# Eight products that nobody reads, in two of four quads of a linear-attention scan, written into the bonus bank

## The chip, the cores and the metric

The kernel runs on one core of a Trainium2 chip. The metric is the device time of one execution in microseconds (us); smaller is better. TensorE (PE) multiplies, VectorE (DVE), ScalarE (ACT) and GpSimd (POOL) do the elementwise work, and SyncE (SP) starts the transfers.

## What is computed

Four layers follow one another on x (4 sequences of 512 tokens, 512 features) with a context of 1024 tokens: two cross-attention layers with a feed-forward part, one grouped cross-attention layer, and last a time-mixing layer. The change lies in the last one, whose core is a scan over the tokens, per head of 16 x 16 state:

```
r, k, v = (xr @ Wr.T), (xk @ Wk.T), (xv @ Wv.T)      # w is the decay, u the bonus
def step(s, rkvw):
    a = k_t[..., :, None] * v_t[..., None, :]
    out = jnp.einsum('bhi,bhij->bhj', r_t, u * a + s)
    s = a + w_t[..., :, None] * s
    return (s, out)
_, out = jax.lax.scan(step, s0, rkvw)
```

Behind the scan come a norm per head, a gate, `Wo`, a second layer norm and a small feed-forward part.

## The kernel before

The last layer is the function `time_mix`. It goes over the four sequences b = 0 to 3. The scan of a sequence runs in 16 quads (4 feature tiles of 128 rows, 4 quads each); this text counts all of them from 0 to 63, quad 16b + q. A quad holds four scans of 128 rows by 512 tokens:

- PE spreads v over the rows (`spread_quad`, L1813 and L1816, into the four banks `wide`). The operands there are fp32 rounded to fp32r, and each product takes a strip of 32 rows of the array.
- DVE multiplies by k (L2218), and runs the four scans (L2230, `TENSOR_TENSOR_SCAN`).
- POOL multiplies each state by r (L2103, `mix_y`).
- PE sums over the rows of a head (`gather_quad`, L1825, into the bank `got`, which collects four quads). POOL may start on quad n only when quad n - 1 is gathered (`pool.wait_ge(s_g, n)`), since it writes the same four buffers `y_j`.
- Once in four quads PE makes the bonus (`bonus_heads`, L1833, into the bank `extra`), which DVE takes in L2198 and hands back with the semaphore `s_bm`.

Between these every engine does side pieces: the projections of the next sequence, and the gates and the rest of the layer for this one and the one before. `Beside` hands them out by slot numbers written by hand: after the quad's own work `side.take(slot)` issues all pieces that are due. All engines work through their instructions in program order, and PE's loop over the quads is

```
for q in range(QUADS):
    if q:
        gather_quad(b, q - 1)
    if q + 1 < QUADS:
        spread_quad(b, q + 1)
    if q % 4 == 2:
        bonus_heads(FT * b + q // 4)
    side.take(4 * q + 3)
```

So the side pieces of quad n lie between the gather of quad n - 1 and the gather of quad n, and a delay in them delays the gather of quad n. PE's side pieces are L1687 (turning tiles), L1695 and L1703 (products with the large weights), L1711 and L1713 (low-rank mix), L1725, L1740, L1746, L1773, L1778 and L1783.

Of the kernel before, what the change touches and what calls it, by code (L numbers as in the profile page):

```python
# [16 lines left out]
FT = D // P  # L17
# [1532 lines left out]
def time_mix(nc, dram, spill, out):  # L1550
# [14 lines left out]
    with ExitStack() as ctx:  # L1565
        def sb(what, shape, dt=F32):
            return ctx.enter_context(nc.sbuf_tensor(f"mix_{what}", shape, dt))

        def sem(what):
            return ctx.enter_context(nc.semaphore(f"mix_{what}"))  # L1570
# [3 lines left out]
        extra = ctx.enter_context(nc.psum_tensor("mix_extra", [P, T], F32))  # L1574
# [3 lines left out]
        spread = sb("spread", [P, 4, P], F32R)  # L1578
# [43 lines left out]
        s_ru, s_ruk, s_bh, s_bm, s_og = (sem(n) for n in ("ru_ready", "ruk_ready", "bonus_summed", "bonus_ready", "og_ready"))  # L1622
# [41 lines left out]
        def _(pe):  # L1664
# [97 lines left out]
            def gates(b):  # L1762
                for o, slot in enumerate((1, 5, 6, 10)):
                    yield slot
                    pe.wait_ge(s_mix, FT * (5 * b + 5))
                    feature_major("g", b, o, mixed[0])
# [36 lines left out]
            def spread_quad(b, q):  # L1803

                m, n = FT * b + q // 4, QUADS * b + q
                if q % 4 == 0:
                    pe.wait_ge(s_vhi, m + 1)
                    pe.wait_ge(s_vlo, m + 1)
                for jj in range(4):
                    if n:  # L1810
                        pe.wait_ge(s_a, 4 * (n - 1) + jj + 1)
                    row = slice(32 * jj, 32 * jj + 32)
                    pe.matmul(wide[jj][:, :], spread[row, q % 4, :], v_hi[row, :], start=True, stop=False, tile_position=(32 * jj, 0))  # L1813
                for jj in range(4):
                    row = slice(32 * jj, 32 * jj + 32)
                    pe.matmul(wide[jj][:, :], spread[row, q % 4, :], v_lo[row, :], start=False, stop=True, tile_position=(32 * jj, 0)).then_inc(s_sp, 1)  # L1816

            def gather_quad(b, q):

                m, n = FT * b + q // 4, QUADS * b + q  # L1820
                pe.wait_ge(s_y, 4 * n + 4)
                if q % 4 == 0 and m:
                    pe.wait_ge(s_og, m)
                for jj in range(4):
                    last = pe.matmul(got[32 * jj:32 * jj + 32, :], gather[:, q % 4, :], y_j[jj][:, :], start=(q % 4 == 0), stop=(q % 4 == 3),  # L1825
                                     tile_position=(0, 32 * jj), skip_group_check=True)
                last.then_inc(s_g, 1)

            def bonus_heads(m):
                pe.wait_ge(s_ruk, m + 1)  # L1830
                if m:
                    pe.wait_ge(s_bm, m)
                pe.matmul(extra[:, :], heads[:, :], ruk[:, :], start=True, stop=True).then_inc(s_bh, 1)  # L1833

            pe.wait_ge(s_const, CONSTS * 16)
            pe.wait_ge(s_spread, 1)
            Beside(projections(0)).take(END)
            for b in range(B):
                side = Beside(gates(b), *([rest(b - 1)] if b else []), *([projections(b + 1)] if b + 1 < B else []))
                spread_quad(b, 0)  # L1840
# [5 lines that stand above are left out]
                    if q % 4 == 2:  # L1846
                        bonus_heads(FT * b + q // 4)
                    side.take(4 * q + 3)
                gather_quad(b, QUADS - 1)
                side.take(END)  # L1850
            Beside(rest(B - 1)).take(END)
# [477 lines left out]
```

## Time and profile before

| | |
|---|---|
| median of 3 runs | 5229.22 us (5223.06 to 5231.47) |
| the profiled execution | 5236.78 us |
| its span, first to last instruction | 5235.0 us |
| mean granted TensorE clock over the span | 0.904 |
| the four scans together | 4097 us to 5129 us of the span |
| granted clock there | 0.78 |

The profile is of one execution. A share of busy time says how long an engine had an instruction under way. The granted clock is a share of full speed: 1.00 is 2.4 GHz and 0.50 is 1.2 GHz, and a value between them is a mean over a stretch that holds both. A matmul of fp32 operands stands in the trace as two instructions, one of fp32r operands as one. Matmul records overlap at their ends, so what a run of them costs is read from start to start.

### The profile page before, as it was taken

How to read it: one execution, taken by the hardware profiler on the slowest of the kernel's cores; microseconds unless marked ns; L12 is line 12 of the kernel's file. 1: busy time of each engine (PE TensorE's matmuls, PEld its weight loads, DVE VectorE, ACT ScalarE, POOL GpSimd, SP SyncE). 2: the span in 40 equal slices, each digit the busy share in tenths (PEclk: the TensorE clock that was granted, in tenths of full speed). 3: DMA queues.
4: the chain of work that ended last, by engine and by line, in shares of the span. 5: the costliest groups of instructions: out<-in, count | busy, mean ns of one | idle time of the engine just before them, and what ended most of it. 6: DMA issues, size and time to landing. Idle time of an engine off the chain costs nothing. (4 is left out here: it accounts for less than half of the span.)

```text
span 5235.0 us, 74778 instructions
## 1 busy us (share of the span) xinstructions
PE 4460.4 (85%) x27968; PEld 2789.1 (53%) x27968; DVE 3078.0 (59%) x4439; ACT 2359.4 (45%) x3645; POOL 2117.0 (40%) x1783
## 2 busy tenths in 40 slices
PE   8997799969995999969997999999985777878866
PEld 7886344427874444348875777777762222323222
DVE  2113577725543777635536888888863565566682
ACT  2112377742222677722236888888851112222121
POOL 1102477755324577644431000000032564665572
PEclk9998799989997999989998999999996767888878
DMA  5442333312223333122223111111112100010101
GB/s 205 161 149 101 112 98 97 97 61 93 85 77 119 86 101 99 57 85 89 92 81 99 31 51 31 51 30 31 27 54 77 40 17 32 33 48 32 49 24 48
DMA packets 213151, 386.45 MB, mean 74 GB/s; under 512 B 34496, under 2 KB 78400, under 8 KB 205344
## 3 DMA queue, kind: packets, MB, share of 16 engines
q1 hardware_dynamic: 212768, 381.22, 22.3%
q8 instruction: 255, 4.18, 0.3%
q14 instruction: 128, 1.05, 0.1%
HBM read 278.33 MB, written 102.76 MB: 73 GB/s over the span
## 5 line engine op out<-in xcount | busy, mean ns | idle before, releaser
L730 DVE CUSTOM_DVE_ANT_0 at_unused<-at_score,at_mask 128x1024 f32<-128x1024 f32 x512 | 607.1, 1216 | 294.5 <-PE at_score L556 237.1
L711 ACT ACTIVATE at_probs_t<-at_flat,at_key_bias 128x512 f32<-128x512 f32 x1024 | 649.3, 685 | 265.1 <-PE at_flat L574 255.2
L642 POOL TENSOR_TENSOR at_pair<-at_probs_t 128x512 f32<-128x512 f32 x512 | 642.0, 1286 | 162.4 <-ACT at_probs_t L711 151.7
L1037 DVE CUSTOM_DVE_ANT_0 at_probs<-at_score,at_mask 128x1024 f32<-128x1024 f32 x512 | 617.6, 1221 | 109.7 <-PE at_score L888 83.6
L903 PE MATMUL at_half<-at_ident,at_probs 128*128 128x128 f32 x4096 | 571.0, 284 | 58.4 <-issue 44.3
L996 ACT ACTIVATE at_probs<-at_probs,at_low 128x1024 f32<-128x1024 f32 x512 | 594.1, 1161 | 0.2 <-DVE at_low L1037 0.2
L903 PEld LDWEIGHTS at_half<-at_ident,at_probs 128*128 128x128 f32 x4096 | 454.5, 144 | 186.6 <-DVE at_probs_t L1027 93.1
L2103 POOL TENSOR_TENSOR mix_y<-mix_r_t,mix_state 128x512 f32<-128x512 f32 x256 | 409.7, 1615 | 345.1 <-PE mix_got L1825 215.5
L574 PE MATMUL at_flat<-at_q_st,at_k_st 128*128 128x512 f32 x1024 | 422.2, 454 | 31.9 <-ACT at_probs_t L711 18.1
L992 ACT COPY at_probs_t<-at_half 128x512 f32<-128x512 f32 x608 | 348.4, 590 | 167.6 <-PE at_half L903 159.8
L2230 DVE TENSOR_TENSOR_SCAN mix_state<-mix_w_t,mix_s,mix_a 128x512 f32<-128x512 f32 x256 | 403.1, 1618 | 4.6 <-POOL mix_y L2103 4.6
L981 POOL COPY at_v<-at_v_all 128x128 f32<-128x128 f32 x32 | 9.4, 296 | 976.7 <-PE at_head_out L918 976.7
L1695 PE MATMUL mix_bank<-mix_mixed,mix_w_big 128*128 128x512 f32 x640 | 333.6, 681 | 52.2 <-POOL mix_mixed L2058 19.0
L556 PE MATMUL at_score<-at_k_st,at_q_st 128*128 128x512 f32 x1024 | 316.5, 426 | 70.5 <-ACT at_ident_r L694 45.9
L574 PEld LDWEIGHTS at_flat<-at_q_st,at_k_st 128*128 128x128 f32 x1024 | 173.1, 188 | 380.7 <-ACT at_probs_t L711 225.0
L1027 DVE COPY at_probs_t<-at_half 128x512 f32<-128x512 f32 x416 | 286.3, 688 | 90.5 <-PE at_half L903 88.9
L1295 ACT ACTIVATE ff_hid<-ff_half,ff_vec 128x512 f32<-128x512 f32 x128 | 88.4, 691 | 523.8 <-PE ff_half L40 523.8
L2004 ACT ACTIVATE mix_state<-mix_s 128x1 f32<-128x1 f32 x256 | 50.8, 201 | 529.9 <-POOL mix_y L2103 529.8
L918 PE MATMUL at_head_out<-at_probs_t,at_v 128*32 128x128 f32 x8192 | 278.9, 277 | 0.0
L556 PEld LDWEIGHTS at_score<-at_k_st,at_q_st 128*128 128x128 f32 x1024 | 197.5, 200 | 151.3 <-DMA at_key_u<-in_mask_t 46.7
L583 PE MATMUL at_head_out<-at_probs_t,at_v 128*32 128x512 f32 x2048 | 274.4, 608 | 0.0
L1695 PEld LDWEIGHTS mix_bank<-mix_mixed,mix_w_big 128*128 128x128 f32 x640 | 137.6, 221 | 250.9 <-issue 218.8
(250 smaller groups left out, 8549.9 us busy)
## 6 DMA issues: line engine op xcount, KB each, us to landing
at_k_st<-spill_k SPq DMA_DIRECT2D x384, 128.0 KB, 2.6
at_q_st<-spill_q SPq DMA_DIRECT2D x576, 64.0 KB, 2.2
ff_w_fc<-in_w_fc SPq DMA_DIRECT2D x128, 256.0 KB, 2.7
ff_w_pr<-in_w_pr SPq DMA_DIRECT2D x128, 256.0 KB, 2.9
mix_w_big<-in_m_big SPq DMA_DIRECT2D x32, 1024.0 KB, 4.5
spill_k<-kv_k_hi SPq DMA_DIRECT2D x72, 256.0 KB, 2.0
spill_k<-kv_k_lo SPq DMA_DIRECT2D x72, 256.0 KB, 2.3
spill_v<-kv_v_st SPq DMA_DIRECT2D x72, 256.0 KB, 2.0
```

Source lines behind the costliest of these rows:

```text
L556: last = pe.matmul(buffer(n, t)[:, 512 * s:512 * s + 512], q_st[n % 3][:, j, qt * P:qt * P + P], k_st[n % 3][:, j, 512 * s:512 * s + 512], ...
L574: pe.matmul(flat[j % 2][:, :], k_st[n % 3][:, j, kt * P:kt * P + P], q_st[n % 3][:, j, :], start=True, stop=True).then_inc(s_flat, 1)
L642: last = pool.tensor_tensor(pair[(4 * n + kp) % 3][:, j, :], probs_t[2 * kp % 4][:, j, :], probs_t[(2 * kp + 1) % 4][:, j, :], ALU.add)
L711: act.activation(probs_t[k % 4][:, j, :], flat[j % 2][:, :], ACT.Exp, bias=key_bias[:, col:col + 1], scale=-1.0).then_inc(s_exp, 1)
L730: dve.tensor_tensor_reduce(out=unused[t % 2][:, :], in0=buffer(n, t)[:, :], in1=mask[b % 2][:, :], scale=1.0, scalar=3.0e38, op0=ALU.add, ...
L903: last = pe.transpose(half[s][:, c * P:c * P + P], probs[t % RING][:, (4 * s + c) * P:(4 * s + c + 1) * P], ident[:, :])
L992: act.copy(probs_t[t // HPG % 2][:, t % HPG, 4 * s:4 * s + 4, :].rearrange("p a b -> p (a b)"), half[s][:, :]).then_inc(s_pta, 1)
L996: act.activation(probs[t % RING][:, :], probs[t % RING][:, :], ACT.Exp, bias=low[m % 2][:, t:t + 1], scale=-1.0).then_inc(s_exp, 1)
L1037: dve.tensor_tensor_reduce(out=probs[t % RING][:, :], in0=score[:, t % 2, :], in1=mask[b % 2][:, t // HPG, :], scale=1.0, scalar=3.0e38, o ...
L1695: last = pe.matmul(dst[:, :], w[:, ft, o * P:o * P + P], x[:, ft, :], start=(ft == 0), stop=(ft == FT - 1))
L2103: pool.tensor_tensor(y_j[jj][:, :], r[:, ft, :], state[jj][:, 0:T], ALU.mult).then_inc(s_y, 1)
L2230: dve.tensor_tensor_scan(state[jj][:, 1:T + 1], t["w"][:, ft, :], a_j[jj][:, :], s0[:, b, ft, j:j + 1], ALU.mult, ALU.add).then_inc(s_st, 1)
```

## The change

In the quads with q % 4 of 0 and 1, behind the side pieces and so just ahead of that quad's gather, PE makes eight products of the constant `spread` with itself into `extra`. They are 128 rows by 128 columns by 512 tokens in fp32r, and nothing reads what they write. They raise no semaphore and wait only on `s_bm`, that DVE has taken the last bonus out of the bank.

```
+            def keep_busy(m):
+
+                if m:
+                    pe.wait_ge(s_bm, m)
+                for _ in range(8):
+                    pe.matmul(extra[:, :], spread[:, 0, :], spread[:, :, :].rearrange("p j m -> p (j m)"), start=True, stop=True)
+
             pe.wait_ge(s_const, CONSTS * 16)
...
                     if q % 4 == 2:
                         bonus_heads(FT * b + q // 4)
                     side.take(4 * q + 3)
+                    if q % 4 < 2:
+                        keep_busy(FT * b + q // 4)
                 gather_quad(b, QUADS - 1)
```

There are 32 such places with 256 products in all. Three stretches show what now stands in PE's row. The first is that of quad 16, the first of sequence 1, behind a mean over the heads (L1773) and a piece of the gate (L1695):

```order
 L1773 MATMUL mix_bank<-mix_v_t,mix_heads_out 128x512 x4
 L1695 MATMUL mix_bank<-mix_mixed,mix_w_big 128x512 x4
+L1840 MATMUL mix_extra<-mix_spread 128x512 x8
 L1825 MATMUL mix_got<-mix_y,mix_gather 32x512 x4
 L1813 MATMUL mix_wide<-mix_v_hi,mix_spread 128x512 x4
```

The gather of quad 16 (L1825) and the spreads of quad 18 now stand behind eight products more. The next two are quads 40 and 41 of sequence 2, on PE again, behind the decay's second product (L1746) and two pieces of v (L1695):

```order
 L1740 MATMUL mix_bank<-mix_mixed,mix_w_td 64x512 x4
 L1746 MATMUL mix_bank<-mix_lora_two,mix_w_two 128x512 x4
+L1840 MATMUL mix_extra<-mix_spread 128x512 x8
 L1825 MATMUL mix_got<-mix_y,mix_gather 32x512 x4
 L1813 MATMUL mix_wide<-mix_v_hi,mix_spread 128x512 x4
 L1816 MATMUL mix_wide<-mix_v_lo,mix_spread 128x512 x4
 L1695 MATMUL mix_bank<-mix_mixed,mix_w_big 128x512 x8
+L1840 MATMUL mix_extra<-mix_spread 128x512 x8
 L1825 MATMUL mix_got<-mix_y,mix_gather 32x512 x4
 L1813 MATMUL mix_wide<-mix_v_hi,mix_spread 128x512 x4
```

Both gathers there stand behind the new products. The last is quad 56 of sequence 3, where PE has no side piece at all, and behind it quad 57:

```order
 L1813 MATMUL mix_wide<-mix_v_hi,mix_spread 128x512 x4
 L1816 MATMUL mix_wide<-mix_v_lo,mix_spread 128x512 x4
+L1840 MATMUL mix_extra<-mix_spread 128x512 x8
 L1825 MATMUL mix_got<-mix_y,mix_gather 32x512 x4
 L1813 MATMUL mix_wide<-mix_v_hi,mix_spread 128x512 x4
 L1816 MATMUL mix_wide<-mix_v_lo,mix_spread 128x512 x4
 L1695 MATMUL mix_bank<-mix_mixed,mix_w_big 128x512 x8
+L1840 MATMUL mix_extra<-mix_spread 128x512 x8
 L1825 MATMUL mix_got<-mix_y,mix_gather 32x512 x4
```

In quad 56 the products follow the spreads directly. On the other engines no instruction moves; lines below the new function are numbered 7 or 9 higher.

## Rows read from the trace of the kernel before

**Rows 1.** The page, part 2: 40 slices of the span, busy tenths and granted clock
```profile
PE   8997799969995999969997999999985777878866
PEclk9998799989997999989998999999996767888878
```

**Rows 2.** Windows over the scans, each engine's busy time, then clock, DMA share, GB/s
```profile
core 0: us, PE busy (x) PEld busy (x) DVE busy (x) ACT busy (x) POOL busy (x), PEclk, DMA share, GB/s
4097.00:5129.00 1032.00, 772.73 (x2242) 285.05 (x2243) 694.17 (x736) 221.76 (x525) 631.19 (x426) 0.78 0.09 32
```

**Rows 3.** Waits within the scans: us in total, times, longest
```profile
POOL mix_y L2103 <- PE mix_got L1825: 215.5, 35, 13.8
PE mix_got L1825 <- POOL mix_y L2103: 109.7, 18, 13.9
```

**Rows 4.** Timeline of PE at the first layer's projections, fp32r products of 128 rows
```profile
17.18 0.63 PE L40 MATMUL kv_bank<-kv_c_hi,kv_w_lo 128*128 128x512 f32 x1
...
20.59 0.63 PE L39 MATMUL kv_bank<-kv_c_lo,kv_w_hi 128*128 128x512 f32 x1
...
21.91 0.39 PE L40 MATMUL kv_bank<-kv_c_hi,kv_w_lo 128*128 128x512 f32 x1
...
23.74 0.39 PE L39 MATMUL kv_bank<-kv_c_lo,kv_w_hi 128*128 128x512 f32 x1
```

**Rows 5.** Timeline around the gather of quad 16, PE, then POOL
```profile
4349.59 5.33 PE L1695 MATMUL mix_bank<-mix_mixed,mix_w_big 128*128 128x512 f32 x8 [2.51 <-DVE mix_r_t L2165]
4354.85 1.06 PE L1825 MATMUL mix_got<-mix_y,mix_gather 128*32 128x512 f32 x8
...
4356.03 1.53 POOL L2103 TENSOR_TENSOR mix_y<-mix_r_t,mix_state 128x512 f32<-128x512 f32 x1 [4.59 <-PE mix_got L1825]
```

**Rows 6.** Timeline of PE around the gathers of quads 40 and 41
```profile
4790.62 3.78 PE L1746 MATMUL mix_bank<-mix_lora_two,mix_w_two 64*128 64x512 f32 x4 [7.71 <-ACT mix_w_t L1893]
4794.33 1.93 PE L1825 MATMUL mix_got<-mix_y,mix_gather 128*32 128x512 f32 x8
4796.20 0.80 PE L1813 MATMUL mix_wide<-mix_v_hi,mix_spread 32*128 32x512 f32 x4
...
4797.35 8.47 PE L1695 MATMUL mix_bank<-mix_mixed,mix_w_big 128*128 128x512 f32 x16
4808.34 1.06 PE L1825 MATMUL mix_got<-mix_y,mix_gather 128*32 128x512 f32 x8 [2.51 <-POOL mix_y L2103]
4809.33 0.50 PE L1813 MATMUL mix_wide<-mix_v_hi,mix_spread 32*128 32x512 f32 x4
```

**Rows 7.** Timeline behind the gather of quad 17, PE, then DVE and POOL
```profile
4365.75 1.07 PE L1825 MATMUL mix_got<-mix_y,mix_gather 128*32 128x512 f32 x8
...
4374.29 1.97 PE L1687 MATMUL mix_bank<-mix_ident,mix_xn_a 128*128 128x128 f32 x8 [3.82 <-ACT mix_xa_a L1893]
...
4367.69 6.72 DVE L2230 TENSOR_TENSOR_SCAN mix_state<-mix_w_t,mix_s,mix_a 128x512 f32<-128x512 f32 x4
...
4369.10 6.38 POOL L2103 TENSOR_TENSOR mix_y<-mix_r_t,mix_state 128x512 f32<-128x512 f32 x3 [4.63 <-issue]
```

**Rows 8.** Timeline of PE, gathers that wait for POOL: quads 0, 9, 56, 60 and 61
```profile
4110.36 1.77 PE L1825 MATMUL mix_got<-mix_y,mix_gather 128*32 128x512 f32 x8 [1.97 <-POOL mix_y L2103]
...
4237.51 1.08 PE L1825 MATMUL mix_got<-mix_y,mix_gather 128*32 128x512 f32 x4 [4.88 <-POOL mix_y L2103]
...
5039.77 1.93 PE L1825 MATMUL mix_got<-mix_y,mix_gather 128*32 128x512 f32 x8 [13.88 <-POOL mix_y L2103]
...
5091.02 1.93 PE L1825 MATMUL mix_got<-mix_y,mix_gather 128*32 128x512 f32 x8 [9.14 <-POOL mix_y L2103]
...
5101.08 1.06 PE L1825 MATMUL mix_got<-mix_y,mix_gather 128*32 128x512 f32 x8 [1.87 <-POOL mix_y L2103]
```

**Rows 9.** Windows over two stretches at the lower clock, columns as in Rows 2
```profile
4397.00:4418.00 21.00, 7.57 (x22) 2.69 (x23) 11.93 (x10) 1.63 (x6) 19.31 (x14) 0.51 0.00 1
4732.00:4759.00 27.00, 22.08 (x38) 7.20 (x38) 17.92 (x26) 1.12 (x4) 12.67 (x10) 0.50 0.02 9
```

## The prediction

> **What bounds the kernel now.** I read the page first, then windows over the scans, the waits there, and the timeline of PE around single gathers. The page shows PE busy for seven tenths or more of most slices, and the one long stretch with a lower granted clock is the last quarter, the time-mixing layer [rows 1]. Its four scans take 1032 us with a mean clock of 0.78: so 0.44 of it, 454 us, ran at 1.2 GHz and the rest at 2.4 GHz. PE is busy for 773 us of it, POOL for 631 and DVE for 694 [rows 2]. No engine is full; what counts is who waits for whom at the gather. POOL waited for PE's gather 35 times, 215.5 us in all, and PE's gather for POOL 18 times, 109.7 us [rows 3]. There are 64 gathers, so in 46 of them PE came from its side pieces without a pause for POOL and the gather was made as soon as its turn came; the next quad's first `mix_y` starts at its end. For most quads PE's row is therefore the path, and the place just ahead of the gather, where the change puts its products, is the worst place for cover.
>
> **What the change adds.** It removes and moves nothing. It adds 256 products of fp32r in 32 places, and a wait on `s_bm` that never holds: the bonus it asks for was taken by DVE ahead of the scans of the quad whose gather PE has just made. Writing `extra` early costs DVE nothing for the same reason.
>
> **The price of eight.** The trace has the same shape and type in the first layer. At half clock eight of them take from 17.18 to 20.59, 3.41 us; at full clock from 21.91 to 23.74, 1.83 us [rows 4]. Those rows use changing weights and the new ones always the same; I take them as equal. The Trainium skill's page "TensorE: Matmul & The Clock Gate", section "Back-to-back issue gap", gives 512 columns / 2.4 GHz + 2.5 ns, an estimate of 216 ns for one or 1.73 us for eight, where this trace has 229 ns for one; by the page the sum below would be 1 us smaller (eleven places by 0.1 us).
>
> **The 32 places, one by one.** I looked up for each what stands ahead of its gather, what clock it had, and when the next `mix_y` began.
> - Nine gathers waited for POOL anyway, and the products lie in that wait: quad 0 (1.97 us idle), 9 (4.88), 56 (13.88), 60 (9.14), 61 (1.87) [rows 8], 41 (2.51) [rows 6], 25, 53 and 57, where for the last two part of the cover is POOL's own late start behind the gather. Cost 0. If that cover were gone they would cost 9 x 1.83 = 16.5 us or somewhat more.
> - Three (quads 17, 33, 49) are covered by DVE: the gather of quad 17 ends at 4366.82, but `mix_y` starts only at 4369.10, since the scan it reads began on DVE at 4367.69. That leaves 2.28 us, more than 1.83, and PE itself next waits 3.82 us for ACT, which follows POOL [rows 7]. Cost 0. In quads 4 and 32 the same cover is about 1.2 us, and 0.6 us is left in each: 1.2 us together.
> - Eleven stand at full clock with no cover: quads 1, 12, 16, 20, 28, 29, 36, 44, 45, 48, 52. In quad 16 the gather follows L1695 without a gap and POOL, idle for 4.59 us, starts 0.1 us behind its end [rows 5]. What the gather is late, POOL is late, the states' columns and DVE's next scans are late, and PE's later side pieces, which wait for DVE, ACT and POOL pieces of the same quads, are late too. Cost 11 x 1.83 = 20.1 us.
> - Seven stand at half clock with no cover: quads 5, 8, 13, 21, 24, 37, 40. In quad 40 PE comes from L1746, gathers in 1.93 us where a gather at full clock takes 1.06, and spreads in 0.80 where it takes 0.50 [rows 6]. Cost 7 x 3.41 = 23.9 us.
>
> Together 45.2 us. The scans are followed by a tail that starts from the last gather, so a delay in them reaches the end whole.
>
> **What the clock gives back.** Rows show both directions. In quad 40 the clock was low while PE waited for ACT and made four products of 64 rows, and rose only within L1695: its 16 instructions took 8.47 us where the full clock needs less [rows 6]. The seven places at half clock are followed by work of 5 to 6 us at half clock (gather, two spreads, and a bonus or the first instructions of a side piece). If eight dense products lift the clock before that work, about 2.5 to 3 us of it come back, at each. Whether they do I can't read from before; I take about half, 1.6 us, so 11 us for the seven, and 2 us more where quads 0 and 9 keep or gain the clock. In the other places there is nothing to keep: the stretches at low clock begin in waits elsewhere. From 4397 to 4418 PE was busy 7.6 of 21 us, around the gather of quad 19, where no products are put; from 4732 to 4759 it fell inside the side piece of quad 37, ahead of that quad's products, with PE busy 22 of 27 us on products of few rows [rows 9].
>
> **Sum.** 45.2 - 13 = 32 us. The profiled execution took 5236.8 us, span 5235.0; it would become 5269. It lies 7.6 us above the median of the runs, 5229.2, so the predicted median is 5229.2 + 32 = 5261 us, 0.6% slower.
>
> **Bounds.** If all 32 were uncovered and at half clock it would be 109 us, which the nine idle gathers exclude. Nothing given back and quads 4, 32, 53 and 57 charged in full gives 45.2 + 6 = 51 us, 5280. If two thirds of the eleven at full clock find cover that I did not see, and the seven give back the whole 2.5 to 3 us, it is 45 - 13 - 21 = 11 us, 5240.
>
> **Rivals.**
> - *The clock holds and the kernel gets faster.* After a low stretch a quad pays about 0.9 us on the gather, 0.5 on spreads, 1 on a bonus and 1.7 on four instructions of L1695 at half clock, some 4 us. With 45 us spent it decides from 11 quads regained; if 17 quads were regained it would be 70 us back, net 25 faster, 5204; half of that is 5217. For it: 454 us at half clock. Against it: the long pauses (up to 13.88 us, rows 8) stand where eight products cover 1.83 us of them, or in quads with q % 4 of 2 and 3 that get none. Chance 0.09. The page of the Trainium skill named above has this rule too, in its section "HAM oscillation — how this bites in real kernels": pauses throttle the array, and feeding it avoids that. By that rule the kernel would get faster; this trace agrees only in that the clock falls behind pauses.
> - *Covered.* The engines' rows are coupled with slack of some us in many quads (POOL waited without PE, DVE's scans run up to a quad ahead). If what PE loses is mostly taken from waits of its own, behind ACT and DVE, the cost is 0 to 10 us: about 5234. For it: PE idle 259 us of the scans (1032 - 773). Against it: most of those waits end on work that itself starts from a gather. Chance 0.15.
> - *Nothing comes back.* The clock rises too late, or the longer row shifts other pieces into low stretches: 51 us or more, 5280 to 5295. Chance 0.2.
> - Forecast, 5245 to 5275: chance 0.56.
>
> **How the numbers follow.** A measurement of this kernel can tell about 0.2%, 10 us. Faster by more than that: the first rival, 0.09. Within it: most of the second, 0.13. Slower: 0.78. For 8 in 10 I leave out the faster rival and the far end of the third: 5232 to 5288 us.
>
> **What the profile after would show.** L1840 (the new products) starts 0.23 us apart at full clock and 0.43 at half, 256 of them, 59 to 75 us in all. Scans of about 1064 us; granted clock there up from 0.78 to 0.81 at most 0.84; PE's waits for POOL at the gather down by some 17 us from 109.7, and POOL's for PE up from 215.5 by some 30. The tail unchanged. Quads 16, 28, 29, 44 and 45 longer by 1.8 us each.
>
> **What would make it wrong.** A scan clock of 0.88 or more means that the first rival was right. L1840 closer together than 0.22 us, or the waits L1711 <- DVE and L1687 <- ACT shorter by what PE was delayed, would mean the second.

## The result, and the profile after

| | before | with the change |
|---|---|---|
| median | 5230.35 us (5223.06 to 5236.3, 4 runs) | 5266.66 us (5261.63 to 5269.6, 4 runs) |
| ratio, 95% interval | | 1.0069 [1.0052, 1.0087] |
| profiled execution, span | 5236.78 us, 5235.0 us | 5266.23 us, 5264.3 us |
| mean granted clock over the span | 0.904 | 0.91 |

The change makes the kernel 36 us slower. 5261 us was forecast, 32 us over the median of that time.

The granted clock in the page of the changed kernel (40 slices of the span) stands against [rows 1]:

```profile
PEclk9998799989997999989998999999987777878878
```

The last quarter has the higher digits of the granted clock here. The windows over the scans, first spread to last gather, with busy time of each engine, clock, DMA share and GB/s:

```profile
core 0: us, PE busy (x) PEld busy (x) DVE busy (x) ACT busy (x) POOL busy (x), PEclk, DMA share, GB/s
4093.90:5158.60 1064.70, 819.45 (x2497) 330.08 (x2497) 687.34 (x735) 221.36 (x525) 622.02 (x425) 0.80 0.09 31
5158.60:5257.60 99.00, 75.32 (x168) 32.21 (x168) 23.54 (x35) 25.05 (x36) 20.17 (x16) 0.84 0.13 45
```

Counted in the same way, the scans of before took 1030.5 us (4097.3 to 5127.8) with a clock of 0.782, so they are 34.1 us longer now at 0.804. The tail behind them, up to PE's last instruction, went from 100.4 to 99.0 us, and the scans began 3.4 us earlier: together 34.1 - 1.4 - 3.4 = 29.3 us, the two spans' difference. All of the loss lies in the scans. What lies ahead of them is the same in every kernel of this text and still differs: over the eleven profiles the first spread starts between 4086.8 and 4106.1 us. So a kernel is judged by its median here, and a profile tells where the time lies. The waits within them, in us, times and longest, as in [rows 3]:

```profile
POOL mix_y L2112 <- PE mix_got L1825: 279.6, 41, 14.6
PE mix_got L1825 <- POOL mix_y L2112: 96.8, 16, 11.0
```

PE waits 13 us less for POOL at the gather, and POOL 64 us more for PE.

From here on the length of a quad is the time from the end of the gather before to the end of its own, read off PE's timeline. These are the changes against before, in us:

| places | as the prediction sorted them | change |
|---|---|---|
| 1, 12, 16, 20, 28, 29, 36, 44, 45, 48, 52 | full clock, uncovered: 20.1 | 2.0, 2.3, 1.9, 1.8, 1.9, 0.6, 2.0, 2.1, 0.7, 1.8, 1.6: 18.7 |
| 5, 8, 13, 21, 24, 37, 40 | half clock, uncovered: 23.9 | 1.9, 3.4, 1.8, 2.5, 3.7, 2.5, 3.7: 19.5 |
| 6, 9, 14, 22, 25, 38, 41 (9, 25 and 41 hold products too, in waits for POOL) | the quads behind those seven | -2.1, -0.2, -0.3, -1.3, -0.8, -1.2, -0.8: -6.7 |
| 17/18, 33/34, 49/50 | covered by DVE: 0 | +1.6/-2.5, -0.1/-2.3, +1.0/-1.8: -4.1 |
| 4, 32 | 0.6 each | 1.2, 3.3: 4.5 |
| 0, 53/54, 56, 57, 60, 61 | in waits for POOL: 0 | -1.2, +1.4/-1.9, 0, 0, 0, 0: -1.7 |
| 2/3, 42, 43 | nothing | +2.1/-3.1, 1.9, 1.3: 2.2 |
| the others | nothing | 1.7 |

One profile stands behind each of these numbers, and an unchanged quad can move by 1 to 2 us between profiles. Quad 62, which has no product in any kernel, is 1.6 us longer in six of the ten other profiles and unchanged in four. In the last kernel of this text (`e9_behind`), whose first product stands in quad 21, quads 2, 3 and 6 already differ by +1.7, -1.4 and -1.3. So the entries for 2/3 and 6 may owe little to the products.

Quad 16 can be followed in PE's timeline of the changed kernel, against [rows 5]:

```profile
4354.59 5.37 PE L1695 MATMUL mix_bank<-mix_mixed,mix_w_big 128*128 128x512 f32 x8 [2.37 <-DVE mix_r_t L2174]
4359.40 2.40 PE L1840 MATMUL mix_extra<-mix_spread 128*128 128x512 f32 x8
4361.73 1.06 PE L1825 MATMUL mix_got<-mix_y,mix_gather 128*32 128x512 f32 x8
```

From L1695 to the gather it was 5.26 us and is 7.14 now: eight products at full clock cost 1.88 us. The strip (the run of eight) is itself 2.33 us long, from its first start to the gather's, but 0.45 us of that is time in which its predecessor was still running. Quad 40 shows the half clock, and quad 41 what follows, against [rows 6]:

```profile
4809.84 3.78 PE L1746 MATMUL mix_bank<-mix_lora_two,mix_w_two 64*128 64x512 f32 x4 [7.71 <-ACT mix_w_t L1902]
4813.55 3.78 PE L1840 MATMUL mix_extra<-mix_spread 128*128 128x512 f32 x8
4817.26 1.91 PE L1825 MATMUL mix_got<-mix_y,mix_gather 128*32 128x512 f32 x8
4819.09 0.51 PE L1813 MATMUL mix_wide<-mix_v_hi,mix_spread 32*128 32x512 f32 x4
...
4819.76 7.13 PE L1695 MATMUL mix_bank<-mix_mixed,mix_w_big 128*128 128x512 f32 x16
4826.33 2.40 PE L1840 MATMUL mix_extra<-mix_spread 128*128 128x512 f32 x8
4830.40 1.06 PE L1825 MATMUL mix_got<-mix_y,mix_gather 128*32 128x512 f32 x8 [1.67 <-POOL mix_y L2112]
```

Here the strip costs 3.71 us, with nothing overlapped. The clock comes up behind it, as was hoped: the spreads start 0.34 us apart where they took 0.59, and L1695 takes 7.13 us where it took 8.47. But PE then stands at the next gather and waits for POOL. L1695 ends 7.80 us after the first spread starts, 1.8 us sooner than before (9.62), and quad 41 is only 0.8 us shorter. The clock's part in those 0.8 us shows only beside a kernel without products in quad 41, which is the second experiment.

### The profile page after: what moved, and what is told of

Its sections match the earlier page's. It is cut to its first block and busy times, and to the rows that moved or that the text cites. A ratio compares the mean times of both kernels' runs of the same rounds, so it can differ in the third digit from the quotient of the medians.

```text
span 5264.3 us, 75290 instructions
## 1 busy us (share of the span) xinstructions
PE 4503.4 (86%) x28224; PEld 2831.1 (54%) x28224; DVE 3071.6 (58%) x4439; ACT 2357.9 (45%) x3645; POOL 2107.8 (40%) x1783
## 5 line engine op out<-in xcount | busy, mean ns | idle before, releaser
L1695 PE MATMUL mix_bank<-mix_mixed,mix_w_big 128*128 128x512 f32 x640 | 332.7, 679 | 53.3 <-POOL mix_mixed L2067 23.9
L1695 PEld LDWEIGHTS mix_bank<-mix_mixed,mix_w_big 128*128 128x128 f32 x640 | 136.8, 220 | 250.4 <-issue 211.5
```

Source lines behind the costliest of these rows:

```text
L1695: last = pe.matmul(dst[:, :], w[:, ft, o * P:o * P + P], x[:, ft, :], start=(ft == 0), stop=(ft == FT - 1))
```

## The experiments

My theory: the change costs what its products take on PE's row where nothing covers them, and the rest comes back from slack and from the clock. The rivals were that the cost does not depend on the place, and that the clock pays for it.

### Only the covered places, only the uncovered ones

```diff
-                    if q % 4 < 2:
+                    if QUADS * b + q in (0, 9, 17, 25, 33, 41, 49, 53, 56, 57, 60, 61):
```

> The eight products only in the twelve places that the prediction called covered: quads 0, 9, 25, 41, 53, 56, 57, 60, 61 (gather waits for POOL) and 17, 33, 49 (POOL waits for DVE). Theory (a product costs its own time on PE's row where nothing covers it, and nothing where something does): 96 products for 0 to 2 us, less what the clock returns in the quads behind, which the trace after puts at 1 to 2 us each for 17, 33, 49, 53 and 25: 5222 to 5230 us, ratio 0.998 to 1.000. Rival (every place costs about the mean, 36 / 32 = 1.1 us): 13 us slower, 5243 us.

Measured: 5230.47 us (5224.81 to 5241.39, 12 runs), before 5234.51 (17 runs), ratio 0.9991 [0.9983, 1.0]. 96 products cost nothing. The profile shows it place by place. PE around quads 17 and 18 there, against [rows 7]:

```profile
4366.68 3.67 PE L1695 MATMUL mix_bank<-mix_mixed,mix_w_big 128*128 128x512 f32 x8 [0.74 <-ACT mix_w_t L1902]
4369.79 2.42 PE L1840 MATMUL mix_extra<-mix_spread 128*128 128x512 f32 x8
4372.14 1.07 PE L1825 MATMUL mix_got<-mix_y,mix_gather 128*32 128x512 f32 x8
...
4378.82 1.97 PE L1687 MATMUL mix_bank<-mix_ident,mix_xn_a 128*128 128x128 f32 x8 [3.02 <-ACT mix_xa_a L1902]
...
4395.80 1.07 PE L1825 MATMUL mix_got<-mix_y,mix_gather 128*32 128x512 f32 x8
```

and POOL at the same place:

```profile
4373.62 6.39 POOL L2112 TENSOR_TENSOR mix_y<-mix_r_t,mix_state 128x512 f32<-128x512 f32 x3 [4.64 <-PE mix_got L1825]
```

This profile runs 4.53 us later than before's at this place. Without that, the gather of quad 17 is 1.86 us later (4372.14 against 4365.75), `mix_y` starts where it did (4373.62 against 4369.10, 4.52), and so does the gather of quad 18 (4395.80 against 4391.27, 4.53). PE's wait for ACT ahead of L1687 shrank from 3.82 to 3.02 us, and the spreads of quad 19, which took 1.73 us before (4366.75 to 4368.48), take 0.66 and make up the rest. So quad 17 is longer by 1.9 and quad 18 shorter by 1.9. Quads 33/34 and 49/50 (+1.8/-1.8) and 53/54 (+1.4/-1.4) do the same; quad 57 keeps 0.6, and the scans are 0.6 us longer in all.

The other half of the change:

```diff
-                    if q % 4 < 2:
+                    if q % 4 < 2 and QUADS * b + q not in (0, 9, 17, 25, 33, 41, 49, 53, 56, 57, 60, 61):
```

> The eight products only in the other twenty places. Theory: nearly the whole cost of the change and a little more, since the places that gave time back are gone: 36 to 42 us slower than before, 5266 to 5272 us. Rival (even share): 20 x 1.1 = 23 us, 5253 us.

Measured: 5269.2 us (5264.03 to 5279.11, 6 runs), before 5234.51, ratio 1.0065 [1.0052, 1.0078], scans +37.6 us in the profile. These 20 places (the eighteen uncovered ones, and quads 4 and 32) carry the whole loss. The rival that the places don't matter is out.

This kernel also shows what the products in quads 25 and 41 do. They lie in a wait for POOL and cost nothing, and they keep the clock up. PE's gather of quad 41 without them:

```profile
4831.51 1.94 PE L1825 MATMUL mix_got<-mix_y,mix_gather 128*32 128x512 f32 x8 [3.46 <-POOL mix_y L2112]
```

It waits 3.46 us and then runs at half clock, 1.94 us; in the changed kernel it waits 1.67 us behind the products and takes 1.06. Quads 25 and 41 are as long as before here (0.0 each) and 0.8 us shorter in the changed kernel. So in both kernels POOL came about 0.85 us sooner, which is slack, and only the higher clock let PE keep it.

### Sixteen products in each place

```diff
-                for _ in range(8):
+                for _ in range(16):
```

> Sixteen products in all 32 places instead of eight. Theory: the eighteen uncovered places and quads 4 and 32 pay a second eight at 1.83 us, or up to 3.41 where the clock is still low: 37 to 50 us on top; the places with a cover near 2 us (quads 0, 25, 41, 57, 61, 17, 33, 49, 53) run out of it and pay 1 to 1.8 us each, 9 to 16 us; the long waits of 9, 56 and 60 still cover 3.7 us. Together 46 to 66 us over the changed kernel, 5313 to 5333 us. Rival (once eight have lifted the clock, the second eight come back as faster work behind them): under 30 us over it, below 5297.

Measured: 5306.55 us (5296.66 to 5310.72, 4 runs), ratio 1.0129 [1.0114, 1.0143]; scans +67.2 us, so 33 us over the change. This lies between the two, below my theory's range. The second eight cost 33 us in 32 places: where the first eight stood at half clock the second ones are mostly at full (quad 8 went from +3.4 to +4.7, 24 from +3.7 to +5.3, 40 from +3.7 to +5.2), at full clock they cost about 2 us more (quad 20 +1.8 to +4.1, 36 +2.0 to +3.9, 48 +1.8 to +3.7), and the quads behind give back a little more (22 -1.8 after -1.3, 38 -1.9 after -1.2). Not every place fits: quads 0 to 7 together are 0.5 us shorter than before with sixteen, and 0.9 us longer with eight. So in these profiles the uncovered places of quads 1 and 5 cost next to nothing that lasts.

### The same products on a quarter of the rows

If the clock had paid back a part, products that use 32 of the 128 rows should pay back less. They write the same bank with the same count.

```diff
-                    pe.matmul(extra[:, :], spread[:, 0, :], spread[:, :, :].rearrange("p j m -> p (j m)"), start=True, stop=True)
+                    pe.matmul(extra[:, :], spread[0:32, 0, :], spread[0:32, :, :].rearrange("p j m -> p (j m)"), start=True, stop=True, tile_position=(0, 0))
```

> Eight products in the same 32 places, with only 32 of the 128 rows of the array (the first strip of spread as both operands). Each should take as long on PE's row as a full one. Theory (part of the cost comes back because full products lift or hold the clock): strips lift it less, so the return seen behind the half-clock places (about 13 us in quads 6, 18, 22, 34, 38, 50, 54) goes and the products themselves stay at half clock longer: 10 to 20 us slower than the changed kernel, 5277 to 5287 us, granted clock in the scans below 0.80. Rival (the return is only slack in the row that takes up delay, the clock has no part): the same time as the changed kernel, 5262 to 5270.

Measured: 5270.92 us (5260.85 to 5277.26, 6 runs), before 5234.51, ratio 1.0067 [1.0053, 1.0081], the same as the change within the intervals: the rival's time, to 1 us, and not the 5277 to 5287 of the theory. The windows over the scans of this kernel:

```profile
4087.50:5157.40 1069.90, 834.89 (x2497) 332.91 (x2497) 684.70 (x735) 221.61 (x525) 620.70 (x425) 0.79 0.09 31
```

The scans are 39.4 us longer than before, the change's 34.1, and the clock (0.789 worked out from the same trace, before 0.782, the change 0.804) stayed low. Quad 21 and what follows it show both sides. First the changed kernel:

```profile
4452.84 3.78 PE L1840 MATMUL mix_extra<-mix_spread 128*128 128x512 f32 x8
4456.55 1.35 PE L1825 MATMUL mix_got<-mix_y,mix_gather 128*32 128x512 f32 x8
4457.83 0.50 PE L1813 MATMUL mix_wide<-mix_v_hi,mix_spread 32*128 32x512 f32 x4
...
4466.78 3.77 PE L1711 MATMUL mix_bank<-mix_lora,mix_w_maa 32*128 32x512 f32 x4 [5.25 <-DVE mix_mixed L2165]
```

then the one with 32 rows:

```profile
4442.11 4.40 PE L1840 MATMUL mix_extra<-mix_spread 32*128 32x512 f32 x8
4446.44 1.94 PE L1825 MATMUL mix_got<-mix_y,mix_gather 128*32 128x512 f32 x8
4448.30 0.80 PE L1813 MATMUL mix_wide<-mix_v_hi,mix_spread 32*128 32x512 f32 x4
...
4457.25 3.77 PE L1711 MATMUL mix_bank<-mix_lora,mix_w_maa 32*128 32x512 f32 x4 [4.05 <-DVE mix_mixed L2165]
```

The gather and the spread there stayed at half clock, 1.94 and 0.80 us, where full rows got 1.35 and 0.50. From the start of the gather to the start of L1711 it is 10.81 us, of them 4.05 in a wait for DVE, so PE came there after 6.76 us. With full rows it is 10.23 us, 5.25 of them waiting: PE came after 4.98. The clock brought PE there 1.8 us sooner, and the wait took 1.2 us of that. The quads behind give back the same with either: quad 22 -1.3 and -1.4, 38 -1.2 and -1.4, 25 and 41 -0.8 and -0.8, 18 -2.5 and -2.6. This looks like slack of waits alone, but it isn't a test with the clock left out: behind the 32 rows too the gathers of quads 25 and 41 ran at full clock (1.06 us), where they took 1.94 without any product.

Two places show the clock's return openly, quads 29 and 45, which cost 0.6 and 0.7 us with full rows and 2.5 and 2.6 with 32. PE in quad 29 before, with the change, and with 32 rows:

```profile
4581.15 5.62 PE L1703 MATMUL mix_bank<-mix_w_big,mix_r_t 128*128 128x512 f32 x8
4586.69 1.06 PE L1825 MATMUL mix_got<-mix_y,mix_gather 128*32 128x512 f32 x8
```

```profile
4594.34 5.08 PE L1703 MATMUL mix_bank<-mix_w_big,mix_r_t 128*128 128x512 f32 x8
4598.85 2.39 PE L1840 MATMUL mix_extra<-mix_spread 128*128 128x512 f32 x8
```

```profile
4585.11 6.54 PE L1703 MATMUL mix_bank<-mix_w_big,mix_r_t 128*128 128x512 f32 x8
4591.58 2.10 PE L1840 MATMUL mix_extra<-mix_spread 32*128 32x512 f32 x8
```

The same eight products of L1703 take 5.54 us from start to start before, 4.51 with full rows and 6.47 with 32. The strip in quad 29 costs its full time either way; what makes the quad cheap is that L1711 and L1703 ahead of it ran faster. These two quads are 3.8 of the 5.3 us between the two profiles. The medians do not tell those 5 us from nothing.

### Products only where PE waits

If only the place decides, products laid into PE's longest waits cost nothing and can show what the clock is worth. The first kernel has 308 of them (the sum of the numbers below; a number in the expectation that differs from it is a slip) ahead of gathers that wait, at most 44 in one place; `keep_busy` gets the count as a second argument.

```diff
-                    if q % 4 < 2:
-                        keep_busy(FT * b + q // 4)
+                    fill = {0: 6, 3: 30, 9: 10, 11: 16, 14: 8, 19: 38, 25: 8, 35: 38, 41: 8, 51: 16, 56: 44, 57: 4, 60: 34, 61: 6, 63: 42}.get(QUADS * b + q)
+                    if fill:
+                        keep_busy(FT * b + q // 4 + (q % 4 >= 2), fill)
```

> The same products, but placed by the trace of the kernel before: only ahead of the gathers that wait for POOL there, as many as fit into the wait (quad 3: 30, 9: 10, 11: 16, 14: 8, 19: 38, 35: 38, 56: 44, 60: 34, 63: 42 and some smaller ones, 352 in all). Theory (products in a wait cost nothing, and what the clock returns counts only where the next work lies on the path): the gathers of these quads take 1.06 instead of 1.93 us, for nine of them 0.9 us each, and a little on what follows: 8 to 15 us faster than before, 5219 to 5226, ratio 0.997 to 0.9985. Rival (slack takes up what the clock returns, as in quads 17 and 18 of the run with covered places only): no difference from before, within 3 us.

Measured: 5221.79 us (5218.7 to 5234.05, 11 runs), before 5233.6 (29 runs), ratio 0.9979 [0.997, 0.9987]. 12 us faster, within the 8 to 15 of the theory. Waits of PE over its scans:

```profile
PE mix_got L1825 <- POOL mix_y L2113: 33.8, 18, 8.9
```

109.7 us of waiting became 33.8 with as many waits. The scans are 4.7 us shorter, the tail 2.4, with a clock of 0.82 over the scans. That is 7.1 of the 12 us; the profiled execution is the slowest of the eleven, and where the rest lies it can't show. Quads 19, 35, 51 and 63 are about 0.75 us shorter each, as their gathers ran at full clock, while what quads 9, 56 and 60 gain (0.8 each) the next quad loses again (+0.8, +0.9, +0.9). In quad 3 the clock was down again by the gather (1.93 us). In quad 14 PE first waits 7.1 us for DVE to take the bonus, so the fill comes late, and the quad is 0.6 us longer.

The second kernel fills the waits inside side pieces: 18 products ahead of the first L1703 of the quads 20, 36 and 52, 28 between the halves of L1746 in quads 8, 24 and 40, 20 within L1711 of quad 5, and 74 in the tail (12, 18, 22 and 22).

```diff
                 for o in range(FT):
+                    if o == 2 and b:
+                        keep_busy(FT * (b - 1) + 2, 28)
...
+                    if qt == 0:
+                        keep_busy(*((FT * (b + 1) + 1, 18) if b + 1 < B else (FT * B, 12)))
...
+                if b == B - 1:
+                    keep_busy(FT * B, 22)
                 turn("c", b)
...
-                    if q % 4 < 2:
-                        keep_busy(FT * b + q // 4)
```

> The products in the long waits inside PE's side pieces instead: 18 ahead of the first L1703 of quads 20, 36 and 52 (wait of 7.4 us for POOL), 28 between the two halves of L1746 in quads 8, 24, 40 (7.7 us for ACT), 20 in the first low-rank mix of quad 5 (8.5 us), and 74 in four waits of the tail. Theory: behind these waits PE's row is the path. L1746, gather, spreads and L1695 of quads 8, 24, 40 give back some 4 us each, L1703 of quads 20, 36, 52 about 2 us, the tail 7 to 9 us (its L1783, L1687 and the first L1695 and L1703 at full clock): 20 to 28 us faster than before, 5202 to 5212, ratio 0.9945 to 0.996. Rival (the clock's return is taken up by waits): under 8 us faster.

Measured: 5230.78 us (5221.19 to 5235.48, 11 runs), ratio 0.9995 [0.9986, 1.0004]. My theory's 20 to 28 us did not come; the rival, under 8 us, did. PE in quads 40 and 41 of this kernel (L1750 is L1746 of before, L1852 the products, L1837 the gather), then the window over quad 40:

```profile
4771.00 6.64 PE L1852 MATMUL mix_extra<-mix_spread 128*128 128x512 f32 x28
4778.84 2.36 PE L1750 MATMUL mix_bank<-mix_lora_two,mix_w_two 64*128 64x512 f32 x4 [1.20 <-ACT mix_w_t L1912]
4781.13 1.85 PE L1837 MATMUL mix_got<-mix_y,mix_gather 128*32 128x512 f32 x8
...
4795.13 1.93 PE L1837 MATMUL mix_got<-mix_y,mix_gather 128*32 128x512 f32 x8 [3.64 <-POOL mix_y L2122]
```

```profile
4762.00:4781.13 19.13, 16.93 (x67) 8.39 (x65) 16.00 (x13) 9.17 (x18) 14.80 (x10) 1.00 0.11 46
```

The fill lies within the wait for ACT and the clock of quad 40 is 1.00 instead of 0.80. The second half of L1746 takes 2.29 us to the gather where it took 3.71. The quad is 1.4 us shorter; then the gather of quad 41 waits 3.64 us for POOL, where it waited 2.51 [rows 6], and behind the longer wait it runs at half clock, 1.93 us for 1.06. So 0.9 us is gone again. Quad 24 went from clock 0.71 to 0.95 and is 0.4 us shorter, quad 8 from 0.80 to 1.00 and is not shorter. In these scans (1.7 us longer than before at a clock of 0.802) the higher clock is worth next to nothing. The tail is another matter, 6.9 us shorter in a profile that is the fastest of its eleven runs. The third kernel, with both fills (26 in place of 18), shows it again.

> Both sets at once. Theory: the gains add, and holding the clock through the gather of quads 19 and 35 keeps it up for the L1703 behind: 30 to 40 us faster than before, 5190 to 5202, ratio 0.992 to 0.9945. Rival: no more than the better of the two alone.

Measured: 5220.76 us (5210.3 to 5237.27, 12 runs), ratio 0.9975 [0.9965, 0.9984] against before: 13 us faster than before, and by the two ratios (1.0069 / 0.9975) some 49 us faster than the change. It beats the kernel before and the change, but is no better than the first fill alone, and far from the 5190 to 5202 of my theory; the rival was right. Its windows over scans and tail, then PE's timeline in the tail:

```profile
4102.10:5127.80 1025.70, 865.47 (x2731) 372.88 (x2731) 700.69 (x735) 221.05 (x525) 638.18 (x425) 0.84 0.09 32
5127.80:5222.90 95.10, 88.89 (x242) 44.54 (x242) 23.63 (x35) 25.10 (x36) 20.18 (x16) 0.95 0.14 50
```

```profile
5149.37 13.89 PE L1703 MATMUL mix_bank<-mix_w_big,mix_g_t 128*128 128x512 f32 x32
```

and the same group before:

```profile
5150.66 16.17 PE L1703 MATMUL mix_bank<-mix_w_big,mix_g_t 128*128 128x512 f32 x32 [3.67 <-POOL mix_g_t L2065]
```

In the tail there is no scan to wait for, PE's long groups are the path, and a clock of 0.95 instead of 0.81 makes it 5.3 us shorter (6.9 in the second kernel). In the scans a clock of 0.844 instead of 0.782, over 1026 us, makes 4.8. These are two profiles; the medians give 13 us for scans and tail together.

### Ahead of the gather or behind it

In quads 20 and 36 the time from the start of one gather to the start of the next grew by 3.5 us, twice the price of eight. Before the change, products of 32 columns of L1725 and of the gather alternate there, and the new ones come between. Was that a cost of its own, or had it been carried in from earlier quads? One kernel has the eight ahead of the gather in these two quads alone, the other has them behind it, ahead of the spreads.

```diff
-                    if q % 4 < 2:
+                    if QUADS * b + q in (20, 36):
                         keep_busy(FT * b + q // 4)
```

> Eight products only in quads 20 and 36, ahead of the gather as in the change. In the changed kernel these two quads grew by 3.5 and 3.6 us and not by 1.83. Theory: in the kernel before, the gather's products of 32 columns run interleaved with the last L1725 of 32 columns (starts of 4428.29 and 4428.32); eight products between them end that. Each of the two quads grows by 3.5 us here too, 7 us in all. Rival: the growth comes from delays carried in from earlier quads; here each grows by 1.83 to 2.1 us.

```diff
                         gather_quad(b, q - 1)
+                        if QUADS * b + q in (21, 37):
+                            keep_busy(FT * b + q // 4)
...
-                    if q % 4 < 2:
-                        keep_busy(FT * b + q // 4)
```

> The same eight products directly behind the gathers of quads 20 and 36, ahead of the next spread, so that the gather can interleave as before. Theory: quads 20 and 36 unchanged, quads 21 and 37 longer by 1.8 to 2.1 us each (PE's row; POOL is not delayed, so perhaps less), under 4.2 us in all. Rival: as much as with the products ahead of the gather.

Measured, one run each: 5255.66 and 5234.69 us, before 5240.04. Single runs of before alone spread over 20 us, so only the profiles count. Before, the gather is spread over the end of L1725 (PE's timeline):

```profile
4422.59 5.86 PE L1725 MATMUL mix_bank<-mix_mixed,mix_w_maa 128*128 128x512 f32 x13
4427.86 0.62 PE L1825 MATMUL mix_got<-mix_y,mix_gather 128*32 128x512 f32 x2
4428.29 0.59 PE L1725 MATMUL mix_bank<-mix_mixed,mix_w_maa 128*32 128x512 f32 x1
4428.32 0.60 PE L1825 MATMUL mix_got<-mix_y,mix_gather 128*32 128x512 f32 x2
...
4430.53 0.51 PE L1813 MATMUL mix_wide<-mix_v_hi,mix_spread 32*128 32x512 f32 x4
```

With the eight ahead, in the first of the two kernels, it starts late and is short:

```profile
4431.29 7.15 PE L1725 MATMUL mix_bank<-mix_mixed,mix_w_maa 128*128 128x512 f32 x16
4438.37 2.10 PE L1840 MATMUL mix_extra<-mix_spread 128*128 128x512 f32 x8
4440.40 1.06 PE L1825 MATMUL mix_got<-mix_y,mix_gather 128*32 128x512 f32 x8
4441.39 0.51 PE L1813 MATMUL mix_wide<-mix_v_hi,mix_spread 32*128 32x512 f32 x4
```

From start to start quad 20 grew by 3.8 us and quad 36 by 3.9, with nothing ahead to carry in, so the theory's growth came and the rival is out. But most of it is a matter of where the count begins. Before, the gather starts early and is spread over 2.73 us; now it takes 1.06. From end to end quad 20 is 2.2 us longer and quad 36 2.3, little over the price of eight. The next two quads give 1.5 and 1.4 back. Behind the gather, as the theory had it, the eight cost 0.1 in quads 20 and 36, 0.9 and 1.1 in 21 and 37, and 0.5 comes back in each of 22 and 38. Both kernels keep under 1 us per place at this spot. Their scans are longer by 10.0 and 6.2 us all the same, by steps in later quads with no new products: 1.4 us in quad 32 of both, 2.6 and 2.5 in quad 42, 1.5 and 1.6 in quad 44. These steps lie in PE's own work at a lower clock. L1695 in quad 32, before and in the second kernel:

```profile
4640.68 3.67 PE L1695 MATMUL mix_bank<-mix_mixed,mix_w_big 128*128 128x512 f32 x8 [2.98 <-DVE mix_r_t L2165]
```

```profile
4631.37 5.06 PE L1695 MATMUL mix_bank<-mix_mixed,mix_w_big 128*128 128x512 f32 x8 [2.77 <-DVE mix_r_t L2174]
```

The changed kernel has the same there (5.13 us), and in quad 42 its gather takes 1.94 us where it took 1.06. Why the clock is lower there stays open: with one profile of each I can't tell a consequence of the delay from the spread between executions.

## Why the prediction was right, and where it was off

- **The path and the place.** Right. "The place just ahead of the gather is the worst place for cover": the 18 uncovered places, with quads 4 and 32, give 1.0065, the 12 covered ones 0.9991.
- **The price of eight.** 1.83 us at full clock measured 1.86 to 1.88. At half clock 3.41 measured 3.71, from the strip's start to the gather's. [Rows 4] give the starts within one run, 0.43 us apart, and inside the strip they are 0.43 apart too; the 0.3 us more lie at its two ends, 0.59 from the first product to the second and 0.56 from the last to the gather. The seventh place, quad 13, met both clocks and took 2.9 us. The whole of L1840, start to next start, is 83 us in 32 strips, over the 59 to 75 foreseen: six strips take the 3.71 us, and of most at full clock 0.45 us lies over the predecessor.
- **Eleven at full clock**: 20.1 forecast, 18.7 measured. Quads 29 and 45 cost 0.6 and 0.7, as the clock was higher ahead of their strips; the sum had nothing for that. The others cost 1.6 to 2.3.
- **Seven at half clock**: 23.9 gross, 19.5 measured, and 6.7 of it given back in the quads behind.
- **Three covered by DVE**: 0 was right, and the covered kernel shows the mechanism to 0.01 us. In the changed kernel these pairs even gained 4.1 us, slack that was there once other quads ran late: in the kernel with the 20 other places they gain 3.7 with no product in them.
- **Quads 4 and 32**: 1.2 us forecast, 4.5 measured; mis-sized. In quad 32 the cover was not there, and L1695 ahead of the strip ran partly at half clock (5.13 us for 3.67). Quads 2, 42 and 43 got 2.1, 1.9 and 1.3 us that the sum did not have; in 42 and 43 it is PE's own work at a lower clock. This is the third rival's "shifts other pieces into low stretches", on a small scale.
- **What comes back.** This is the weak step: "If eight dense products lift the clock before that work, about 2.5 to 3 us of it come back". The amount was near: 45.2 - 34.1 = 11.1 us, 13 forecast. The reason was right only in part, and that the sum came out owes something to luck. The clock did rise behind the products in quads 21 and 40, and saved 1.8 us of PE's time in each (against 32 rows, and against before), and the next waits for DVE and POOL took most of it. Most of what the quads behind return is slack, which a lower clock returns as well. What can be put to the clock is some 0.8 us in each of quads 25 and 41, where the products keep the gather at full clock, and 1.9 in each of quads 29 and 45 against products of 32 rows, none of them in the forecast's account. Against that the clock took 1.4 us in quad 32 and over 3 in quads 42 and 43. What it is worth on balance stays open; it is a few us of 1065.
- **The windows.** Scans of 1064 us: 1064.7. Clock 0.81 to 0.84: 0.80, a little under. PE's waits for POOL down by 17: 13. POOL's for PE up by 30: 64. This was mis-sized, most likely because the row counts each late gather in full, also where a later quad returns the loss. The tail unchanged: 99.0 against 100.4. 32 us over the median: 36. Of the signs that were to show it wrong none came: the clock is under 0.88, L1840 starts 0.23 us apart, and while PE's waits of L1687 for ACT went from 9.8 to 8.2 us, those of L1711 for DVE went up, from 20.2 to 23.9.
- **The rival "the clock holds and the kernel gets faster"** is out for this change, and for more than that. Filling PE's waits raised the clock of the scans to 0.844. At 0.782 some 0.436 of 1030.5 us ran at half clock, 449 us; at 0.844 it is 0.312 of 1025.7 us, 320 us. The Trainium skill's page "TensorE: Matmul & The Clock Gate", section "HAM oscillation — how this bites in real kernels", counts half of the throttled time as loss, which would make an estimate of 65 us for these 129. Measured, the scans are 4.8 us shorter. By the runs here the rule does not hold where PE's row is broken by waits for other engines. In the tail the half-clock time fell from 38 us (0.38 of 100.4) to 10 us (0.10 of 95.1). By that page of the Trainium skill this would be an estimate of 14 us. The tail is 5.3 us shorter, over a third of the estimate instead of a thirteenth.

## What to carry to other kernels

Idle products on an in-order engine cost their full time where something waits behind them, and nothing where the engine waits anyway: look up for each place what ended the wait there, and put them only into waits that the trace shows. In this kernel a higher clock was worth most where PE's long groups were the path; behind a short group came the next wait, and it took the gain. Time given back by the quad behind a delay can be slack or clock. To tell them apart, compare how long the same instructions took in both profiles (a gather at 1.06 or at 1.94 us), and look for quads that moved with no change near them before you put a step of 1 to 2 us down to the change.

## What the runs showed of the hardware

- Eight fp32r products of 128 x 128 x 512 with the same weights added 1.86 to 1.88 us to PE's row at full clock and 3.71 us at half. Inside the strip they start 0.23 and 0.43 us apart; at half clock 0.3 us more lie at its two ends.
- The same eight with 32 of the 128 rows take no less (4.33 us to the gather in quad 21, the first of them started while L1711 still ran), and the clock over the scans was 0.789 with them and 0.804 with all rows, at 256 products each, though PE was busy for 835 us with them and 819 with all rows.
- Eight products at half clock did not bring the clock up at once: in quad 40 the gather behind them still took 1.83 us, and only the spreads were at full clock.
- Products of 32 columns ran side by side: the gather's and the last ones of L1725 started 0.03 us apart before. Breaking that up cost 0.1 to 0.3 us: from the start of L1725 to the first spread it was 7.94 us before and is 10.10 with the eight between, of which their strip is 2.03 from its first start to the gather's, or 1.86 by the price above.
- Eight products in a wait of 3.46 us for POOL (quad 41) kept the gather behind it at full clock, 1.06 us; without them it took 1.94.
